# 4-bit weights decoded by a chain of parametric relus, and attention interleaved by feature tiles in column groups

## The edit

- Decoding: the codes are loaded straight into the slot of the decoded tile (14 slots, one for each tile). ScalarE bends them four times in one chain and once in another by a parametric relu (scale, bias and slope below zero as numbers of the instruction). VectorE clamps the first chain, joins the second to it with a floor, and takes the difference to a constant times the scales. GpSimd has no part in it. The first four tiles are decoded in halves, the others whole.
- The scales come as 128 full rows from memory in place of 2 rows spread over 64 partitions each.
- Attention goes by the four tiles of 128 features: queries and keys of one, their placing, and the scores by query of its four pairs, then the next. The maxima go from SBUF to SBUF without the scratch in memory. Four buffers hold exponentials in place of two.
- The weighted values and the sums of the weights are computed by products with 32 columns of weights each, into the four groups of 32 rows of the output bank. VectorE takes the inverses from PSUM itself, with no copy by ScalarE.
- The down projection of the last three tiles comes at the end, and no warming products stand in the norm.

```diff
-BEHIND = 2
-LEAD = 7
-OGROUP = 4
-VW = P + HD
-
-WARM_START, WARM_NORM = 32, (48, 10, 16)
+ROWS = 2 * GROUP * QT
+
+WARM_START, WARM_NORM = 32, (0, 0, 0)
...
-OFFSET, SLOPE = -1.5285329818725613, 0.1219071745872496
-PIECES = [
-    (0.20434856414794955, [('min', 2.7995376852175946)]),
-    (-0.060961373150348525, [('clamp', 5.797950329848202, 9.900649674527209)]),
-    (0.1551359891891483, [('fold', 8.412974450100855), ('fold', 4.227969479396792), ('clamp', 1.1113207905100364, 3.329707304773799)]),
-    (0.12503175437450462, [('fold', 8.163205737897464), ('fold', 0.41840432648423664), ('min', 2.9226700115448696)]),
-]
-
-
-
-PLAIN = 0
-NORM = PIECES[PLAIN][0]
-SCALED = [chain[0][0] == "fold" for _, chain in PIECES]
-BOUNDED = [chain[-1][0] == "min" for _, chain in PIECES]
+CHAIN_A = [(-0.08982729820991721, 1.0121376330134149, -1.3021566944951153),
+           (-1.0, 0.71081108749868, 0.8506528643671762),
+           (-1.0, 0.17567521174601866, 1.0422158664592946),
+           (-1.0, -0.2548280579262117, 2.272574725108702)]
+CLAMP = (-1.346251128626364, 0.2712260928805088)
+CHAIN_B = [(-0.30380719900131203, 2.402582146257253, 0.5885362050594898)]
+FLOOR, OFFSET = -0.5979924528446104, 0.05633101763088923
...
-ACT_STEPS = [('stage', 2, 0), ('line',), ('stage', 3, 0), ('stage', 2, 1), ('stage', 3, 1)]
-DVE_STEPS = [('join', 0), ('stage', 1, 0), ('join', 1), ('stage', 2, 2), ('join', 3)]
-POOL_STEPS = [("join", 2), ("scale",)]
-STEPS = {"act": ACT_STEPS, "dve": DVE_STEPS, "pool": POOL_STEPS}
-
-FINISHED_BY_DVE = (UNITS - 1,)
...
+HALVED = 4
+UNITS = [(tile, n * TILE // 2, TILE // 2) for tile in range(HALVED) for n in range(2)]
+UNITS += [(tile, 0, TILE) for tile in range(HALVED, MT)]
...
+    BENDS = [("a", 0), ("b", 0), ("a", 1), ("a", 2), ("a", 3)]
+
+    def act_steps(self):
+        return [(u, *bend) for u in range(len(UNITS)) for bend in self.BENDS]
+
+    def dve_steps(self):
+        return [(u, step) for u in range(len(UNITS)) for step in ("clamp", "join", "scale")]
...
+    def bend(self, act, u, chain, n):
+        first = n == 0
+        scale, bias, slope = (CHAIN_A if chain == "a" else CHAIN_B)[n]
+        to = self.aside(u) if chain == "a" else self.place(u)
+        if first:
+            act.wait_ge(self.codes_loaded[u], 16)
+            if chain == "a" and u >= SIDES:
+                act.wait_ge(self.joined, u - SIDES + 1)
+            if chain == "b":
+                act.wait_ge(self.bent, self.bends(u, "a", 0))
+            of = self.place(u).bitcast(I32)
         else:
+            act.wait_ge(self.bent, self.bends(u, chain, n - 1))
+            of = to
+        self.nc.scalar.activation(to, of, ACT.Prelu, bias=bias, scale=scale, alpha=slope).then_inc(self.bent, 1)
+
+    def dve_step(self, dve, u, step):
+        to, aside = self.place(u), self.aside(u)
+        if step == "clamp":
+            dve.wait_ge(self.bent, self.bends(u, "a", len(CHAIN_A) - 1))
+            self.nc.vector.tensor_scalar(aside, aside, *CLAMP, ALU.max, ALU.min).then_inc(self.clamped, 1)
+        elif step == "join":
+            dve.wait_ge(self.clamped, u + 1)
+            self.nc.vector.scalar_tensor_tensor(to, to, FLOOR, aside, ALU.max, ALU.add).then_inc(self.joined, 1)
         else:
+            dve.wait_ge(self.joined, u + 1)
+            dve.wait_ge(self.scales_loaded[u % LOADED], 16 * (u // LOADED + 1))
+            self.nc.vector.scalar_tensor_tensor(to, to, OFFSET, self.scales[:, u % LOADED, 0:UNITS[u][2]], ALU.subtract,
+                                           ALU.mult, reverse0=True).then_inc(self.scaled, 1)
 
...
+
+            def weigh(k):
+
+                f, a = divmod(k, 2)
+                pe.wait_ge(exp_done, 2 * k + 2)
+                if k == 0:
                     pe.wait_ge(v_summed, 2 * QT)
-                pe.wait_ge(maxima_done, QT * (half + 1))
-                nc.tensor.transpose(ps_x[half][0:QT * 2 * HALF, 0:P], maxima[:, half].rearrange("p t e g -> p (t e g)"),
-                                    ident[:]).then_inc(rows_done, 1)
-
-            def weigh(g):
-
-                f, i = divmod(g, PAIRS // KT)
-                pe.wait_ge(exp_done, g + 1)
-                if i == 0 and f >= 2:
-
+                if a == 0 and f >= 2:
                     pe.wait_ge(at_done, f - 1)
-                for e in range(2):
-                    a, c = divmod(2 * i + e, OGROUP)
+                for kind in range(2):
                     for keys in range(2):
-                        done = nc.tensor.matmul(ps_o[f % 2][:, L * a + P * keys:L * (a + 1)], v[:, keys, f, a, P * c:P * (c + 1)],
-                                                pt[:, g % 2, e, L * keys:L + P * keys], start=c == 0 and keys == 0,
-                                                stop=c == OGROUP - 1 and keys == 1)
+                        for i in range(2):
+                            for e in range(2):
+                                quarter = 2 * i + e
+                                rows = slice(32 * quarter, 32 * quarter + 32)
+                                left = ones[:, a] if kind else v[:, keys, f, quarter, a]
+                                done = nc.tensor.matmul(ps_o[f % 2][rows, L * kind + P * keys:L * (kind + 1)], left,
+                                                        pt[:, 2 * k % 4 + i, e, L * keys:L + P * keys],
+                                                        start=a == 0 and kind == 0 and keys == 0,
+                                                        stop=a == 1 and kind == 1 and keys == 1, skip_group_check=True)
                 done.then_inc(pv_done, 1)
...
-                nc.vector.reciprocal(inverses[:, f % 2], sums[:, f % 2]).then_inc(inverted, 1)
+                nc.vector.reciprocal(inverses[:, f % 2], ps_o[f % 2][:, L:2 * L]).then_inc(inverted, 1)
                 dve.wait_ge(inverted, f + 1)
-                for a in range(2):
-                    rows = slice(64 * a, 64 * a + 64)
-                    done = nc.vector.tensor_tensor(at_t[rows, f], ps_o[f % 2][rows, L * a:L * (a + 1)],
-                                                   inverses[rows, f % 2], ALU.mult)
-                done.then_inc(at_done, 1)
+                nc.vector.tensor_tensor(at_t[:, f], ps_o[f % 2][:, 0:L], inverses[:, f % 2], ALU.mult).then_inc(at_done, 1)
...
+            pe.wait_ge(warm_set, 1)
+            keep_warm(WARM_START)
+            for n in range(4):
+                project(n)
+            place_features(0)
+            project(4)
+            project(5)
+            pe.wait_ge(mask_done, 5)
+            for g in range(GROUP):
+                scores_by_query(g)
+            place_features(1)
+            project(6)
+            project(7)
+            for g in range(GROUP, 2 * GROUP):
+                scores_by_query(g)
+            place_features(2)
+            project_values(0)
+            for g in range(2 * GROUP, 3 * GROUP):
+                scores_by_query(g)
+            place_features(3)
+            project_values(1)
+            turn_maxima(0)
+            for g in range(3 * GROUP, 4 * GROUP):
+                scores_by_query(g)
+                if g == 3 * GROUP:
+                    turn_maxima(1)
+            turn_maxima(2)
+            scores_by_key(0)
+            scores_by_key(1)
+            turn_maxima(3)
+            for k in range(PAIRS // 2):
+                if k + 1 < PAIRS // 2:
+                    scores_by_key(2 * k + 2)
+                    scores_by_key(2 * k + 3)
+                weigh(k)
+            pe.wait_ge(wo_loaded, 16)
+            pe.wait_ge(exp_done, PAIRS)
+            pe.wait_ge(at_done, KT - 1)
+            project_out(0, range(KT - 1))
+            pe.wait_ge(at_done, KT)
+            for t in range(QT):
+                project_out(t, range(0 if t else KT - 1, KT)).then_inc(o_done, 1)
+            for t in range(QT):
+                turn_tokens(t)
+                pe.wait_ge(xt_copied, t + 1)
+                gate_up(0, slice(t * P, (t + 1) * P), t == QT - 1)
+            for j in range(1, MT):
                 gate_up(j)
+                if j <= MT - HELD:
+                    pe.wait_ge(hid_done, j)
+                    down(j - 1, 0)
+                    down(j - 1, 1).then_inc(down_done, 1)
             for t in range(QT):
+                for j in range(MT - HELD, MT):
+                    if t == 0:
+                        pe.wait_ge(hid_done, j + 1)
+                    done = down(j, t)
+                done.then_inc(added, 1)
...
+        "absmax": np.repeat(absmax, P // 2, axis=1),
```

More of the change, by code:

```diff
@@ new lines, with table, bend, last_unit @@
+UNITS += [(tile, 0, TILE) for tile in range(HALVED, MT)]
+SIDES = 3
+LOADED = 3
+HELD = 3
+HIDDEN = HELD + 2
+def table(identity=False):
+    def bend(x, scale, bias, slope):
+        z = scale * x + bias
+        return np.where(z < 0, (1.0 if identity else slope) * z, z)
+    a = b = np.arange(16.0)
+    for layer in CHAIN_A:
+        a = bend(a, *layer)
+    for layer in CHAIN_B:
+        b = bend(b, *layer)
```

(137 more changed lines are left out.)

494 lines of the change are left out of this document (173 added, 321 removed).

## What the kernel has to compute

```python
def reference(...):
    # attention: b, l, d = 8, 256, 512; 32 heads of 16
    q = (x @ Wq.T + bq).reshape(b, l, h, hd).transpose(0, 2, 1, 3)
    k = (x @ Wk.T + bk).reshape(b, l, h, hd).transpose(0, 2, 1, 3)
    v = (x @ Wv.T + bv).reshape(b, l, h, hd).transpose(0, 2, 1, 3)
    scores = jnp.einsum('bhqd,bhkd->bhqk', q, k) / math.sqrt(hd)
    scores = jnp.where(causal, scores, -jnp.inf)
    att = jax.nn.softmax(scores, axis=-1)
    out = jnp.einsum('bhqk,bhkd->bhqd', att, v)
    attn = out.transpose(0, 2, 1, 3).reshape(b, l, d) @ Wo.T + bo
    x = layernorm(x + attn)

    # feed-forward, 4-bit weights: NF4_CODE has 16 uneven values from -1.0 to 1.0
    def dequant_nf4(q, absmax, shape):          # q: int32 codes 0..15, blocks of 64
        w = NF4_CODE[q.reshape(-1)]
        w = w.reshape(-1, BLOCK) * absmax[:, None]
        return w.reshape(shape)
    Wg, Wu = dequant_nf4(gate_q, gate_absmax, (1792, 512)), dequant_nf4(up_q, up_absmax, (1792, 512))
    Wd = dequant_nf4(down_q, down_absmax, (512, 1792))
    h = silu(x @ Wg.T) * (x @ Wu.T)
    return layernorm(x + h @ Wd.T)
```

## The kernel as it stood

| what | value |
| --- | --- |
| time, median of 3 runs | 253.47 us (252.87 to 254.53) |
| span of the profiled execution (slowest core) | 251.8 us (248.8 to 251.8 us over the cores) |
| DVE (VectorE) busy | 233.8 us, 93% |
| PE (TensorE) busy | 200.3 us, 80% |
| ACT (ScalarE) busy | 147.6 us, 59% |
| POOL (GpSimd) busy | 134.1 us, 53% |
| moved by DMA | 28.57 MB, 113 GB/s |
| first and last gate or up product (L683) start | 129.4 and 240.2 us |
| exponentials (L531), 16 of 802 ns, start | 67.6 to 106.5 us |
| chain that ended last | DVE 60%, issue 18%, DMA 8% |

### One profiled run, no edit

The page is one execution under the profiler, slowest core; times in us unless marked ns, Lnnn a source line. Parts: engine busy times, 40 slices in busy tenths (PEclk is TensorE's granted clock), DMA queues, the critical chain, the costliest instruction groups (busy, mean ns, idle before and its releaser), DMA issues.

```text
span 251.8 us, 2863 instructions; the slowest of 8 cores (248.8 to 251.8 us)
## 1 busy us (share of the span) xinstructions
PE 200.3 (80%) x876; PEld 138.5 (55%) x876; DVE 233.8 (93%) x262; ACT 147.6 (59%) x201; POOL 134.1 (53%) x88
## 2 busy tenths in 40 slices
PE   7399988487877979869599998979497879629690
PEld 6289944244466757734597765655364556315440
DVE  8956899899999999999999999999999999999635
ACT  2078798621675988786557776565466767642000
POOL 8905157505259826525826656666565565666001
PEclk9979999755589999988978888888868888875776
DMA  5999838563334542333343554554554444410002
GB/s 123 284 228 285 218 89 239 143 161 95 79 81 100 109 92 71 106 75 91 92 124 68 93 129 92 117 125 125 125 122 110 99 93 128 87 56 0 0 0 83
DMA packets 11407, 28.57 MB, mean 113 GB/s; under 512 B 1792, under 2 KB 2944, under 8 KB 11008
## 3 DMA queue, kind: packets, MB, share of 16 engines
q1 hardware_dynamic: 11168, 28.32, 45.6%
q10 hardware_dynamic: 224, 0.07, 0.1%
HBM read 27.82 MB, written 0.56 MB: 113 GB/s over the span
## 4 chain that ended last, share of the span: by engine, by line
DVE 60%; issue 18%; DMA 8%; PE 4%; SPq 4%; POOL 3%; ACTq 1%; ACT 1%; DVEq 1%; POOLq 0%
DVE sum L204 31%; DVE piece L190 17%; DMA codes<-q_codes 8%; DVE inverses L574 3%; DVE red L641 2%; PE ps_o L829 2%; DVE hid L667 2%; POOL sum L216 1%; PE ps_s L683 1%; SPq L127 1%; ACTq L519 1%; DVE stack_k L608 1%; DVE maxima L648 1%; DVE at_t L578 1%; ACT piece L176 1%
## 5 line engine op out<-in xcount | busy, mean ns | idle before, releaser
L216 POOL TENSOR_TENSOR sum<-sum,piece 128x768 f32<-128x768 f32 x27 | 59.3, 2198 | 97.3 <-DVE sum L204 97.3
L176 ACT ACTIVATE piece<-codes,fold_at 128x768 f32<-128x768 int32 x56 | 52.0, 929 | 54.3 <-POOL sum L216 47.1
L204 DVE SCALAR_TENSOR_TENSOR sum<-piece,sum 128x768 f32<-128x768 f32 x56 | 76.2, 1361 | 0.7
L176 ACT ACTIVATE piece<-piece,fold_at 128x768 f32<-128x768 f32 x56 | 49.9, 924 | 0.4 <-ACT max_rows L506 0.4
L190 DVE TENSOR_SCALAR piece<-codes 128x768 f32<-128x768 int32 x28 | 49.6, 1770 | 0.0
L204 DVE SCALAR_TENSOR_TENSOR sum<-codes,sum 128x768 f32<-128x768 int32 x28 | 34.7, 1241 | 3.0 <-ACT sum L168 3.0
L683 PE MATMUL ps_s<-xt,w_first 128*128 128x256 f32 x96 | 28.4, 459 | 9.3 <-POOL w_first L222 7.1
L683 PE MATMUL ps_s<-xt,w_rest 128*128 128x256 f32 x128 | 35.5, 441 | 0.0
L683 PEld LDWEIGHTS ps_s<-xt,w_rest 128*128 128x128 f32 x128 | 28.9, 226 | 9.9 <-issue 5.3
L222 POOL TENSOR_TENSOR w_rest<-sum,scales 128x768 f32<-128x768 f32 x16 | 32.8, 2048 | 1.1
L683 PEld LDWEIGHTS ps_s<-xt,w_first 128*128 128x128 f32 x96 | 21.6, 230 | 16.9 <-POOL w_first L222 5.4
(11 more groups left out here) (81 smaller groups left out, 246.9 us busy)
## 6 DMA issues: line engine op xcount, KB each, us to landing
codes<-q_codes SPq DMA_DIRECT2D x28, 384.0 KB, 4.6
scales<-absmax SPq DMA_DIRECT2D x56, 192.0 KB, 4.0
wk<-w_t SPq DMA_DIRECT2D x1, 1024.0 KB, 14.2
wv<-w_t SPq DMA_DIRECT2D x1, 1024.0 KB, 18.2
wo<-w_t SPq DMA_DIRECT2D x1, 1024.0 KB, 8.3
wq<-w_t SPq DMA_DIRECT2D x1, 768.0 KB, 8.7
x_in<-x_t SPq DMA_DIRECT2D x2, 256.0 KB, 4.2
y<-x_tok SPq DMA_DIRECT2D x1, 512.0 KB, 6.0
```

The costliest lines, as they stand in the source:

```text
L176: self.nc.scalar.activation(self.piece[:, u % BUFFERS, i - 1], source, ACT.Abs, bias=self.fold_at[:, n:n + 1], scale=self.magnitude(i) if ...
L204: self.nc.vector.scalar_tensor_tensor(total, piece, value, total, op, ALU.add).then_inc(self.joined["dve"], 1)
L216: operations.tensor_tensor(total, total, self.piece[:, u % BUFFERS, i - 1], ALU.add).then_inc(self.joined["pool"], 1)
```

## Timing with the edit

Run time went down by 21.4%.

The kernel after takes 199.33 us (median of 4 runs, 198.61 to 199.82) against 253.4 us before: a ratio of 0.786, with a 95% interval of 0.783 to 0.788. In the profiled execution the cores span 190.1 to 197.6 us, with a mean granted clock of 0.89 to 0.93.

The account below looks back on a forecast made before the run. VectorE was taken to bound the kernel, slowed partly by GpSimd. 253.5 less 20 us in the feed-forward and 21 us ahead of it gave 212, or 210 us with a higher TensorE clock; 8 chances in 10 between 197 and 227.

Parts of the forecast that it names:

- the spread of one VectorE pass of 768 columns: VectorE decoding: 0.94 us shortest, 2.57 us longest at the same shape; long ones read as running beside a GpSimd pass.
- VectorE's work on the decoding: VectorE decoding: about 177 us becomes 65 us, from 4.6 us (two joins and a clamp) for each of 14 tiles.
- 125 us in all: ScalarE decoding: five passes on every column stay, 1.8 us each for a whole tile, near 125 us.
- The risk that the new function shares no table with the exponential and the silu: ScalarE: 30 table loads and passes half as slow again add 100 us, ending at 290 us; slower had chance 0.03.
- The front: All ahead of the first gate product: attention and norm end near 108 us, 21 us earlier.
- TensorE's 6.4 us for a feed-forward tile: Feed-forward: 49.7 us of TensorE work for about 7.8 tiles; 14 tiles take 90 us in place of 111, saving 20.
- 2 us granted for a higher clock: End of the sum: a denser TensorE perhaps held at a higher clock brings 212 us to 210.

Follow-up runs that it names:

- the old attention and a light decoding: Kernel before, its attention kept, decoding cut to five ScalarE and three VectorE passes, none on GpSimd, some pieces left out: 196.04 us, ratio 0.775.

## Looking back

### Why the prediction was right, and where it missed

**The main cause.** VectorE was the limit (busy for 59.8 of the 60 us from 150 to 210 us), and the larger part of its relief comes from GpSimd having no part in the decoding. With the kernel before and its five VectorE passes, leaving out GpSimd's two passes alone took it from 253.57 to 197.37 us, more than the measured gain; VectorE's passes of the decoding, the same in number and shape, fell from 177.0 to 111.5 us. Cutting VectorE to three passes with GpSimd kept gave 217.73 us; both together gave 196.04 us, so either relieves VectorE. In the kernel after, five VectorE passes with GpSimd's two beside them gave 272.28 us, five without GpSimd 222.63 us, its own three 199.33 us. GpSimd's passes cost 56 us in the old order and 50 us in the new one (there they also took over the product with the scales, and a second clamp stood in its place on VectorE). The two further VectorE passes are another matter: once GpSimd is gone they cost 1.3 us in the old order, where the intervals of the two ratios (0.775 to 0.784 and 0.770 to 0.780) overlap, but 23 us in the new one, which leaves eight tiles to be decoded while the feed-forward runs. The chain of parametric relus holds the whole decoding without GpSimd, in three VectorE passes, and the new kernel needs both; the chain was not tried on the old attention, where the runs left pieces of the decoding out.

**The passes take turns.** The forecast read the spread of one VectorE pass of 768 columns (0.94 to 2.57 us) as GpSimd's doing. That was right: with GpSimd's passes out, and nothing else changed in VectorE's, the clamp of the codes went from 1770 ns on average to 553 ns, no sum took over 0.96 us, and of all these passes the longest, a single clamp, took 0.99 us. VectorE's work on the decoding was put at 65 us; its clamps took 14.0 us, its joins and its products with the scales 25 us each (8 of 0.95 us on half tiles and 10 of 1.76 us on whole ones), 64 us together.

**ScalarE.** Its passes were put at 1.8 us for a whole tile and 125 us in all; they took 1.48 us, 0.84 us for a half, and 107 us in all. The old passes of 0.93 us for a half had their bias in memory, the new ones have it as a number of the instruction. The one old ScalarE pass that had plain numbers, the line, already took 830 ns before. The Trainium skill, ScalarE: Activation LUTs, "What ACT_TABLE_LOAD costs", gives 186 ns + 0.833 ns a column for plain numbers and 93 ns more for a bias in memory; the trace agrees, with 1478 ns on 1536 columns and 838 against 925 ns on 768. The risk that the new function shares no table with the exponential and the silu did not come about: two table loads of 1.28 us stand in the trace before, where the forecast counted one, and two after, with passes of the decoding on both sides of the second.

**The front: right by luck.** It was put at 21 us earlier and came 21.6 us earlier on the slowest core (first gate product at 107.8 in place of 129.4 us). The forecast had ScalarE with 75 us of decoding passes and 25 us of attention ahead of that point, nearly without idle time. It had 58.8 us of decoding passes (59 of them, within the 50 to 61 forecast) and 21 us of other work, and stood idle for 28 us, 8.5 of them for the first codes: too high a price and too little idle time cancelled. Besides, that core had lost time at a granted clock of 0.74 between 40 and 60 us, where the others had 1.00; on those the first gate product starts at 100.3 to 103.7 us. Nor is the front a merit of the new attention as a whole: with the old attention and a light decoding the first gate product started at 113.6 us on the slowest core, so 15.8 of the 21.6 us come from the lighter decoding. By the medians of the cores it is 16 of 26 us (128.4, 112.0 and 102.8 us). The 32-column weighting does bring 7.4 us in the stage of the exponentials, shown by putting back products of 128 columns.

**The step that missed: TensorE's 6.4 us for a feed-forward tile.** It was taken from busy time at a granted clock of 0.78 to 0.81 and kept for the time after, with only 2 us granted for a higher clock. (The 49.7 us that it divides hold the products of 7.3 tiles, 146 at 20 a tile, and not of 7.8; read so, the price would have been 6.8 us and the forecast further off.) The work of a tile at full clock is 3.45 us of gate and up and 1.72 us of down products by the timeline of the kernel after, 5.17 us together, and from 120 to 160 us the clock stayed at 1.00. The feed-forward took 76.9 us between its first and last product, 5.5 us a tile, where some 90 were forecast: it gave 33.9 us in place of 20. That is the difference between 210 and 199.3 us. The time lies within the range of 197 to 227 us, and the direction was right.

The full price could have been read in the trace of before, on another core. One line's products there (shortest, median, longest ns), on the slowest core and then on core 1:

```profile
L683 PE MATMUL ps_s<-xt,w_rest x128: 435/437/631, 145.4 to 205.6; 128*128 128x256 f32 x128
L683 PE MATMUL ps_s<-xt,w_rest x128: 379/379/634, 143.6 to 203.9; 128*128 128x256 f32 x128
```

Cores 0 and 1 took 380 and 379 ns, the other six 437 ns, and all eight waited for the same decoded tiles and ended within 3 us of each other. The lower rate is not a matter of waits alone: on the slowest core it held through 4.38 us of work in the 4.40 us from 151.9 us on, at a granted clock of 0.81. Why six cores had it and two not, and why it is gone in the kernel after, is not shown.

**What the kernel after leaves on the table.** With the old attention and light decoding the feed-forward took 68.8 us (113.6 to 182.4), which is TensorE's work at full clock, 14 x 3.45 + 12 x 1.72 = 68.9 us. The kernel after takes 8.1 us more between the same products (75.1 to 77.0 us on its eight cores), which on the slowest core more than gives back the 5.8 us of its earlier start. One place of it, in the timeline of the kernel after:

```profile
159.22 0.96 DVE L132 TENSOR_SCALAR side<-side 128x1536 f32<-128x1536 f32 x1 [2.75 <-ACT side L126]
160.21 1.76 DVE L135 SCALAR_TENSOR_TENSOR w_c<-w_c,side 128x1536 f32<-128x1536 f32 x1
...
162.01 1.76 DVE L139 SCALAR_TENSOR_TENSOR w_c<-w_c,scales 128x1536 f32<-128x1536 f32 x1
163.68 0.75 DVE L535 TENSOR_TENSOR hid<-ps_s,silu_g 128x256 f32<-128x256 f32 x2
...
164.15 3.68 PE L668 MATMUL ps_o<-w_b,hid 128*128 128x512 f32 x4 [2.19 <-DVE hid L535]
```

VectorE decodes the last tile (clamp, join, scale, 4.5 us) before the hidden features that TensorE waits for. TensorE idles for 2.2 us, and the four down products after it take 3.68 us: the granted clock is 0.54 in them. All eight cores have these 2.2 us, but not the same clock behind them; on core 0 the same products take 1.98 us:

```profile
159.45 1.98 PE L668 MATMUL ps_o<-w_b,hid 128*128 128x512 f32 x4 [2.19 <-DVE hid L535]
```

More goes at the start of the feed-forward, where TensorE waits 2.3 us for the transposed tokens (4.93 us of work in the 7.2 us from 107.8 on) and its clock is at 0.86, and at 0.93 until 125 us. With the old attention and the light decoding, which keeps the 74 warming products in the norm, the clock was 1.00 from 107 us on; whether they would pay in the kernel after was not tried.

### What to carry to other kernels

Where GpSimd and VectorE both read SBUF, count the time that a GpSimd pass holds VectorE up, not only the time that it takes over; in the kernel before the help of two passes cost 56 us. Look at the shortest and longest of one instruction's form: a spread of 2.7 to 1 with the same shape was contention here, and the shortest was the price without it. Leaving the other engine's passes out shows it. Before busy time of TensorE at a lowered clock goes into a sum, look for the same products at full clock, also on the other cores; slack must be counted in the stage where the work is placed, not over the span. And where the time is that of the slowest core, see whether the others tell the same story.

### What the runs showed of the hardware that was not expected

- A VectorE pass with one input, the clamp of int32 codes, is stretched by GpSimd as much as those with two: 553 ns without GpSimd's passes, 2160 ns as the median with them (a sum: 952 ns, and 2574 ns at its longest).
- In the kernel after TensorE idles for 2.2 us on all eight cores ahead of the same four down products. They then took 1.98 us on cores 0 and 3, 2.83 to 3.07 us on four cores, and 3.46 and 3.68 us on cores 1 and 5. The Trainium skill, TensorE: Matmul & The Clock Gate, "What's actually happening", has the clock fall after an idle stretch and rise again with work; the trace agrees on six of the cores, on core 5 with a granted clock of 0.54 from 164.15 to 167.83 us and 1.00 behind it, while cores 0 and 3 kept 1.00.
- Products with 32 columns of weights in four groups overlap: by the timeline of the kernel after, 32 instructions for two pairs of heads took 1.7 us (0.86 us with the values and 0.83 us with the ones), though there are twice as many of them as with 128 columns, where groups of four followed each other every 0.65 us, 2.6 us for 16.
- With the old attention and the light decoding, all eight cores had TensorE at work for 30.0 of the 30 us from 120 to 150 us, each with a granted clock of 1.00. In the kernel before, with less work, six of the eight cores ran at 0.81 and 437 ns for a product of 256 columns, while cores 0 and 1, of the same die as cores 2 and 3, took 380 and 379 ns; why, is not shown.
